# Ten pipeline stages of a transformer layer: from one program with barriers for each stage to one program per engine with running semaphore counts

### What is the reference?

```python
x = L0_attn_x                                   # (8, 512, 128)
xn = _layernorm(x)
s = _L0_attn_ref(xn, ...)                       # layernorm, 16 heads of 8, q and k normalised, softmax, out_w
g = _silu(_L0_ffn_ref(xn, ...))                 # top-1 routed experts, with capacity
x = x + s * g
xn = _layernorm(x)
s = _L1_attn_ref(xn, ...)                       # attention in segments of 64, with a memory
g = _silu(_L1_ffn_ref(xn, ...))                 # fp4-rounded gate, up and down projections of width 352
x = x + s * g

def _L0_attn_ref(x, ln_w, ln_b, qkv_w, qkv_b, out_w, out_b):
    h = (x - mu) / jnp.sqrt(var + EPS_LN) * ln_w + ln_b
    qkv = (h @ qkv_w.T + qkv_b).reshape(B, N, 3, NUM_HEADS, HEAD_DIM)
    ...
    q = q / jnp.maximum(jnp.linalg.norm(q, axis=-1, keepdims=True), EPS_NORM)
    k = k / jnp.maximum(jnp.linalg.norm(k, axis=-1, keepdims=True), EPS_NORM)
    attn = jax.nn.softmax(jnp.einsum('bhqd,bhkd->bhqk', q, k) * scale, axis=-1)
    out = jnp.einsum('bhqk,bhkd->bhqd', attn, v)
    ...
    return x + out @ out_w.T + out_b
```

### What was edited?

The loop and the ten blocks are replaced by one block, in which each engine runs its parts of all ten stages one after the other. There is no barrier and no clearing of semaphores between stages; instead every wait adds `was`, the count that the semaphore reached by the end of all earlier stages. Where the barrier had protected a buffer, a wait on its last user takes its place: a PSUM bank's next writer waits for that bank's last reader alone. The reset of the gather's DMA state is done once, behind the last stage.

```diff
+        Counts = namedtuple("Counts", type(s)._fields)
...
-        def stage(nxt, attn, prev, prev2):
-
+        flat_qk = qk[:].rearrange("p a t c -> p (a t c)")
+        flat_n = qk_n[:].rearrange("p a t c -> p (a t c)")
+
+        STAGES = ((0, False, None, None), (1, True, None, None), (2, True, 0, None),
+                  *((b + 3, True, b + 1, b) for b in range(BATCH - 3)),
+                  (None, True, BATCH - 2, BATCH - 3), (None, False, BATCH - 1, BATCH - 2), (None, False, None, BATCH - 1))
+
+        def counts(stages):
+
+            n = sum(nxt is not None for nxt, _, _, _ in stages)
+            a = sum(attn for _, attn, _, _ in stages)
+            p = sum(prev is not None for _, _, prev, _ in stages)
+            q = sum(prev2 is not None for _, _, _, prev2 in stages)
+            return Counts(
+                xn_in=n, stats_b=TT * n, moments_b=TT * n, var_b=n, rstd_b=n, h0_done=TT * n, h0_turned=n, h0_t_done=n,
+                qkv_done=TT * n, qkv_kept=2 * TT * n, squared=n, newton_done=12 * n, rnorm_done=n, scaled=n, high_done=2 * n,
+                low_done=2 * n, xn_biased=n,
+                qk_turned=GROUPS0 * a, qk_kept_act=2 * a, qk_kept_dve=2 * a, v_kept=a, scores_done=STEPS * a, exp_done=STEPS * a,
+                pv_done=STEPS // 2 * a, o_kept=GROUPS0 * a,
+                o_turned=(GROUPS0 - 1) * a + p, den_done=(GROUPS0 - 1) * a + p, on_done=(GROUPS0 - 1) * a + p,
+                x_in=16 * p, moe_in=2 * p, gathered=16 * TT * p, tanh_done=p, on_turned=p, on_t_done=p, proj_done=p, s0_done=p,
+                x1_steps=2 * p, x1_done=p, stats_c=TT * p, moments_c=TT * p, var_c=p, rstd_c=p, xn1_done=TT * p, xn1_turned=p,
+                xn1_t_done=p, x1_kept=p, xq_done=10 * p, xq_turned=p, xq_t_done=p,
+                gu_done=TT * q, gtanh_done=TT * q, gu_chain=TT * q, h_done=TT * q, hq_done=20 * q, hq_turned=3 * q,
+                hq_t_done=3 * q, down_done=2 * q, dtanh_done=q, ffn_done=q)
...
+        def wait_above(eng, done, n):
+            if n > 0:
+                eng.wait_ge(done, n)
+
+        def sync_stage(sp, was, nxt, attn, prev, prev2):
+
+            before = 1 if prev is not None else 0
+
+            if prev is not None:
+                wait_above(sp, s.x1_done, was.x1_done)
+                sp.dma_start(x_b[:], x_rows[bass.ds(prev, 1)].rearrange("b p a d -> p (b a) d")).then_inc(s.x_in, 16)
...
+        def tensor_stage(pe, was, nxt, attn, prev, prev2):
...
             def scores(pe, m):
                 g, kb, jp = m // 8, m // 2 % TT, m % 2
                 if m % 8 == 0:
-                    pe.wait_ge((s.qk_kept_dve, s.qk_kept_act)[g % 2], g // 2 + 1)
+                    pe.wait_ge((s.qk_kept_dve, s.qk_kept_act)[g % 2], (was.qk_kept_dve, was.qk_kept_act)[g % 2] + g // 2 + 1)
                 if m >= 2:
-                    pe.wait_ge(s.exp_done, m - 1)
+                    pe.wait_ge(s.exp_done, was.exp_done + m - 1)
...
+            if attn:
+                pe.wait_ge(s.low_done, was.low_done)
+                pe.wait_ge(s.high_done, was.high_done)
+                wait_above(pe, s.on_done, was.on_done)
+                turn_qk(pe, 0)
+                wait_above(pe, s.xq_t_done, was.xq_t_done)
+                wait_above(pe, s.ffn_done, was.ffn_done)
+                pe.wait_ge(s.qkv_kept, was.qkv_kept)
+                turn_qk(pe, 1)
+                wait_above(pe, s.exp_done, was.exp_done)
+                scores(pe, 0)
+                scores(pe, 1)
+                wait_above(pe, s.xn1_t_done, was.xn1_t_done)
+                turn_qk(pe, 2)
+                wait_above(pe, s.o_kept, was.o_kept)
+                turn_qk(pe, 3)
+            else:
+                wait_above(pe, s.o_kept, was.o_kept)
+                wait_above(pe, s.on_done, was.on_done)
+                wait_above(pe, s.xn1_t_done, was.xn1_t_done)
+                wait_above(pe, s.xq_t_done, was.xq_t_done)
+                wait_above(pe, s.ffn_done, was.ffn_done)
+            for m in range(STEPS):
...
+        def scalar_stage(act, was, nxt, attn, prev, prev2):
+
+            before = 1 if prev is not None else 0
+
+            for m in range(STEPS):
+                if m < 2 and attn:
+                    g = 2 * m + 1
+                    act.wait_ge(s.qk_turned, was.qk_turned + g + 1)
+                    act.activation(qk_t[:, g].rearrange("p a n -> p (a n)"), bank[QK_BANK[g]][:].bitcast(F16), ACT.Copy)\
+                       .then_inc(s.qk_kept_act, 1)
+                if attn:
+                    act.wait_ge(s.scores_done, was.scores_done + m + 1)
...
+        def gpsimd_stage(g, was, nxt, attn, prev, prev2):
+
+            before = 1 if prev is not None else 0
+
+            if nxt is not None:
+                g.wait_ge(s.var_b, was.var_b + 1)
+                g.tensor_tensor(rstd[:, 0, :], var_eps[:, 0, :], neg_half[:], ALU.pow).then_inc(s.rstd_b, 1)
...
-                    if prev is not None:
-
-                        g.wait_ge(s.gathered, 16 * TT)
-                        g.dma_reset(range(s.gathered.num, s.gathered.num + 1))
...
-            nc.all_engine_barrier(sems_to_clear=s_range)
-
-        stage(0, False, None, None)
-        stage(1, True, None, None)
-        stage(2, True, 0, None)
-        with nc.Fori(0, BATCH - 3) as b:
-            stage(b + 3, True, b + 1, b)
-        stage(None, True, BATCH - 2, BATCH - 3)
-        stage(None, False, BATCH - 1, BATCH - 2)
-        stage(None, False, None, BATCH - 1)
...
+                wait_above(v, s.xn_biased, was.xn_biased)
+                v.tensor_copy(xn_b[:], of_batch(xn_all, nxt)).then_inc(s.xn_in, 1)
+                v.wait_ge(s.xn_in, was.xn_in + 1)
+                moments_of(v, 0, xn_b, s.stats_b, s.moments_b, s.var_b, was.moments_b)
...
+                v.wait_ge(s.proj_done, was.proj_done + 1)
+                wait_above(v, s.xn_biased, was.xn_biased)
...
+        with nc.Block() as block:
+            @block.sync
+            def _(sp):
+                for k, what in enumerate(STAGES):
+                    sync_stage(sp, counts(STAGES[:k]), *what)
+
+            @block.tensor
+            def _(pe):
+                for k, what in enumerate(STAGES):
+                    tensor_stage(pe, counts(STAGES[:k]), *what)
+
+            @block.scalar
+            def _(act):
+                for k, what in enumerate(STAGES):
+                    scalar_stage(act, counts(STAGES[:k]), *what)
+
+            @block.gpsimd
+            def _(g):
+                for k, what in enumerate(STAGES):
+                    gpsimd_stage(g, counts(STAGES[:k]), *what)
+                g.wait_ge(s.gathered, 16 * TT * BATCH)
+                g.dma_reset(range(s.gathered.num, s.gathered.num + 1))
+
+            @block.vector
+            def _(v):
+                for k, what in enumerate(STAGES):
+                    vector_stage(v, counts(STAGES[:k]), *what)
+        nc.all_engine_barrier(sems_to_clear=s_range)
         layer0.close()
         middle.close()
```

More of the change, by code:

```diff
@@ L760, in part_views, with moments_of @@
             return src, all_parts[:, :, 0:4:2, :], all_parts[:, :, 1:4:2, :]
-        def moments_of(v, n, src, stats_done, moments_done, var_done):
+        def moments_of(v, n, src, stats_done, moments_done, var_done, was):
             for i in range(TT):
@@ new lines, in tensor_stage @@
+            for m in range(STEPS):
+                if attn and m + 2 < STEPS:
+                    scores(pe, m + 2)
+                if attn and m in VALUES_FIRST:
+                    values(pe, m)
+                if m == 0 and prev is not None:
+                    turn_o(pe, GROUPS0 - 1)
+                if m == 12 and prev is not None:
+                    pe.wait_ge(s.on_done, was.on_done + 1)
+                    if prev2 is not None:
+                        pe.wait_ge(s.h_done, was.h_done + TT)
+                    elif attn:
+                        pe.wait_ge(s.qk_kept_dve, was.qk_kept_dve + 2)
+                    for i in range(TT):
+                        mm = pe.transpose(bank[7][:, i * P:(i + 1) * P], on[:, i, :], ident[:])
+                    mm.then_inc(s.on_turned, 1)
+                if m == 12 and nxt is not None:
+                    if prev2 is not None:
+                        pe.wait_ge(s.h_done, was.h_done + TT)
+                    elif attn:
+                        pe.wait_ge(s.qk_kept_act, was.qk_kept_act + 1)
+                    for i in range(TT):
+                        pe.wait_ge(s.h0_done, was.h0_done + i + 1)
+                        mm = pe.transpose(bank[6][:, i * P:(i + 1) * P], h0[:, i, :], ident[:])
+                    mm.then_inc(s.h0_turned, 1)
+                if m == 14 and prev is not None:
+                    pe.wait_ge(s.on_t_done, was.on_t_done + 1)
+                    for i in range(TT):
+                        mm = pe.matmul(bank[7][:, i * P:(i + 1) * P], on_t[:, i * P:(i + 1) * P], out_t[:],
+                                       start=True, stop=True)
```

(204 more changed lines are left out.)

384 lines of the change are left out of this document (66 added, 318 removed).

### Where does the old version spend its time?

How to read it: one execution, slowest core, us unless ns; L and a number is a source line. 1 busy time by engine, 2 the same in 40 slices (tenths; PEclk the granted TensorE clock), 3 DMA queues, 4 the chain that set the end, 5 groups by cost and what they waited for, 6 DMA issues and landing times. The chain is left out here.

```text
span 1386.3 us, 35685 instructions
## 1 busy us (share of the span) xinstructions
PE 1154.6 (83%) x14369; PEld 696.2 (50%) x14369; DVE 860.1 (62%) x2181; ACT 805.9 (58%) x1337; POOL 224.7 (16%) x238
## 2 busy tenths in 40 slices
PE   6539979377888988889895488999999999999986
PEld 5326767222233333333333245666666666666665
DVE  6771131324676868677576616777777777777785
ACT  1203334078777778677682135766666667676774
POOL 3006200102011120102101001212121212121221
PEclk9999999688898989899897589999999999999999
DMA  9301301000000000000000023322222222222220
GB/s 268 89 0 40 82 19 32 17 1 15 1 15 11 4 14 0 14 8 7 15 1 15 0 48 87 71 67 67 67 66 67 68 68 68 67 67 67 67 54 8
DMA packets 179553, 60.46 MB, mean 44 GB/s; under 512 B 145256, under 2 KB 176338, under 8 KB 179408
## 3 DMA queue, kind: packets, MB, share of 16 engines
q1 hardware_dynamic: 177360, 54.71, 16.0%
q0 software_dynamic: 2048, 3.71, 0.9%
HBM read 33.30 MB, written 25.56 MB: 42 GB/s over the span
## 5 line engine op out<-in xcount | busy, mean ns | idle before, releaser
L970 ACT ACTIVATE probs<-ps 128x1024 f32<-128x1024 f32 x256 | 252.6, 1029 | 23.9 <-PE ps L808 23.6
L822 PE MATMUL ps<-probs,v_aug 128*32 128x512 f32 x1024 | 148.7, 655 | 1.4 <-ACT probs L970 1.4
L1571 POOL TENSOR_TENSOR att<-att,att_mem 128x512 f32<-128x512 f32 x56 | 71.6, 1278 | 383.8 <-DVE att_mem L1635 383.8
L808 PE MATMUL ps<-qk_t 32*128 32x512 f16 x512 | 100.1, 412 | 24.8 <-ACT probs L970 22.6
L500 ACT ACTIVATE x<-ps,b_t 128x512 f32<-128x512 f32 (+2 forms) x88 | 50.3, 585 | 100.3 <-PE ps L446 99.1
L808 PEld LDWEIGHTS ps<-qk_t 32*128 32x128 f16 x512 | 23.3, 92 | 157.9 <-ACT probs L970 85.7
L1518 ACT ACTIVATE att_t<-ps 64x256 f32<-64x256 f32 x256 | 96.1, 375 | 10.0 <-PE ps L1434 5.3
L1523 ACT ACTIVATE prob<-prob 128x512 f32<-128x512 f32 x64 | 40.4, 631 | 82.4 <-DVE prob L1607 82.4
L1344 PE MATMUL ps<-xn_t_all,wq_t 128*64 128x256 f32 x512 | 70.3, 396 | 8.8 <-ACT att_t L1518 3.6
L1535 ACT ACTIVATE sk<-ps 128x512 f32<-128x512 f32 x64 | 38.2, 597 | 67.6 <-PE ps L1363 67.2
L1603 DVE TENSOR_REDUCE smax<-ps 128x8 f32<-128x512 f32 x64 | 44.2, 690 | 51.3 <-PE ps L1357 50.6
(11 more groups left out here) (272 smaller groups left out, 2424.0 us busy)
## 6 DMA issues: line engine op xcount, KB each, us to landing
vd<-v_stage SPq DMA_DIRECT2D x256, 64.0 KB, 2.0
v_rows<-vd SPq DMA_DIRECT2D x256, 64.0 KB
xs<-zeros SPq DMA_DIRECT2D x1, 2240.0 KB, 10.5
rows<-xs SPq DMA_DIRECT2D x7, 320.0 KB, 4.8
ys<-rows SPq DMA_DIRECT2D x7, 320.0 KB, 2.5
x<-in_L_attn_x SPq DMA_DIRECT2D x8, 256.0 KB, 4.8
x_b<-in_L_attn_x SPq DMA_DIRECT2D x8, 256.0 KB, 2.8
out<-x_all SPq DMA_DIRECT2D x32, 64.0 KB, 1.9
```

The source lines that it names most:

```text
L808: mm = pe.matmul(bank[2 * (m % 2) + k], qk_t[rows_j, g, 1, kb * P:(kb + 1) * P], qk_t[rows_j, g, 0, :], start=True, stop=True)
L822: mm = pe.matmul(bank[4][32 * j:32 * j + 32, :], v_aug[:, kb, g * HG + j, :], probs0[:, (m - 1 + j // 2) % 4, j % 2 * TOK:(j % 2 + 1) * TO ...
L970: act.activation(probs0[:, m % 4, :], ps[:, 2 * (m % 2):2 * (m % 2) + 2, :].rearrange("p a n -> p (a n)"), ACT.Exp, scale=SCALE0).then_inc ...
L1571: g.tensor_tensor(att[:, m % 2], att[:, m % 2], att_mem[:], ALU.add).then_inc(a.att_done, 1)
```

### How fast was the old version?

| what | value |
|---|---|
| median time | 1382.83 us |
| profiled execution: time, span | 1387.98 us, 1386.3 us |
| mean granted TensorE clock | 0.927 |
| TensorE matmul (PE) busy | 1154.6 us (83%) |
| VectorE (DVE) busy | 860.1 us (62%) |
| ScalarE (ACT) busy | 805.9 us (58%) |
| GpSimd (POOL) busy | 224.7 us (16%) |
| exponentials of the first layer, 256 of them | 252.6 us, 1029 ns each |

### What happened to the run time?

Change in run time: -1.6%.

The changed kernel takes 1359.11 us (1357.13 to 1362.02) against 1382.34 us, a ratio of 0.9835 with a 95% interval of 0.981 to 0.9859: 1.65% faster, clear of noise. The forecast was 1361 us, 1351 to 1369. The profiled execution took 1362.02 us with a span of 1360.2 us, 26.1 us less than before; the mean granted clock went from 0.927 to 0.942. The profiled execution before was a long one: 1387.98 us, where 40 other executions of that kernel lie between 1374.31 and 1385.79 us with a mean clock of 0.934.

A forecast was written before the change was run, and what follows sets the result against it. The prediction took the TensorE to ScalarE chain to bound the stages where the change acts. It counted 16.5 us saved from stops and 5 us from the clock, giving 1361 us, range 1351 to 1369.

The forecast's parts named there:

- What bounds the stages: Attention stages: the TensorE to ScalarE chain binds, ScalarE working 44 and TensorE 52 of about 59 us; the change leaves it alone.
- Stops: Between stages: TensorE's barrier waits go, 13.8 + 3.4 + 1.0 = 18.2 us, counted as 16.5 after some 0.2 us per boundary.
- The clock gives 5 us of a possible 12: Five loop stages: without the 2.1 us pause some falls to TensorE's lower clock should not come; about 12 us possible, 5 taken.
- the loop body laid out five times might be dearer to fetch: Loop stages: each engine might pay 4 us a stage more to fetch, ending near 1388 us; chance of slower 0.03.
- steadier work might bring the lower clock for longer: TensorE's clock: steadier work might keep it low for longer, ending near 1388 us; chance of slower 0.03.

### Why was the prediction right?

The main cause of the measured 21 to 23 us is that TensorE no longer stands still between the stages, and this pays twice: about 15 us are the stops themselves (TensorE's standing between a stage's last value products and the next stage's first transposes), and about 7 us are a TensorE clock that is low for a shorter time after them. With only the barriers put back the kernel took 1373.9 us, 14.8 us more than the changed one. With no barrier, but TensorE left idle for 2 us at each boundary, it took 1383.6 us, and the whole gain was gone.

The size of both is read from executions. The 94 timed or profiled executions of eight kernels show, within one kernel, 0.79 us (standard error 0.06) of time for each 0.001 of mean granted clock. The clock went from 0.9341 to 0.9425, 8.4 thousandths, so 6.7 us; of the 21.5 us between the mean spans 14.8 us are left for the stops and all else. The division is an estimate: taken from one kernel alone the 0.79 is anything from 0.5 to 1.1 in those with six executions or more, which would make the clock's part 4 to 10 us. In the profiled executions the five middle stages became 19.15 us shorter. The stops in them were 2.12 + 2.10 + 2.10 + 2.08 + 1.96 = 10.4 us, so 8.8 us are left for the slower matmuls; the clock's part is larger here because the profiled execution before had a clock of 0.927, below that kernel's mean of 0.934.

That it is the idle time, and not the barrier, which lowers the clock, was shown with two kernels that delay TensorE by about 2 us (3.3 to 3.5 us where added transposes met the lower clock) between the stages, and have no barrier. With TensorE idle in that time, while ScalarE made copies, the kernel took 1383.6 us at a mean clock of 0.931, no better than before the change; with TensorE doing transposes nobody needs it took 1366.2 us at 0.948. The idle kernel also has all of a stage's waits moved ahead of its first transposes; that alone, with 0.8 us of idling, left 1359.9 us and a clock of 0.9455. These windows are 8 us around one boundary of each, the idle one first, length and TensorE's busy time in front, clock third from the right:

```profile
605.86:613.86 8.00, 5.94 (x48) 3.94 (x48) 3.27 (x7) 4.28 (x7) 0.00 (x0) 0.58 0.01 2
```
```profile
602.20:610.20 8.00, 5.54 (x76) 3.81 (x73) 4.74 (x9) 3.96 (x6) 0.00 (x0) 1.00 0.01 2
```

They are the clearest pair. Of the seven such windows the idle kernel has six at 0.50 to 0.61 and one at 1.00, the busy one has four at 1.00 and three at 0.79. The changed kernel, with no delay, has one at 1.00, four at 0.79 and two at 0.57 and 0.60.

The Trainium skill, "TensorE: Matmul & The Clock Gate", Part 1, says that the low level is the default state and that activity releases the throttle. By that rule the two kernels should part as they did, and the trace agrees (0.58 and 1.00 in these windows).

Point by point:

- *What bounds the stages: TensorE and ScalarE filling each other's gaps, work unchanged.* Right. ScalarE is busy 43.8 to 44.1 us in each middle stage before and after, VectorE 44.3 to 44.7 us. VectorE has a part in it too: of TensorE's waits in the changed kernel 25.7 us are for ScalarE's exponentials, but 12.8 us for VectorE's xq.
- *Stops: 18.2 us on the path, less 0.2 us for each handing over, so 16.5 us.* Right in sum. The seven stops of 13.8 us went altogether and their handing over cost nothing; the next stage's transposes start while the last value products drain. At the last two boundaries a stop stayed, 0.72 us for ScalarE's copy of bank 4 and 0.89 us for its copy of xq, so they gave 0.98 and 0.77 us instead of 1.7 each. With 1.0 us at the first stage that makes 16.6 us taken away, of which the time shows 14.8 us.
- *The clock gives 5 us of a possible 12, as some falls do not come.* The size came near, 6.7 us, in part by luck, because the manner was wrong: in the profiled execution six of the seven boundaries still have their fall. It begins between the start of TensorE's wait of 2 us for xq (the rounded input of the gated network) and some 1.5 us after the end of that wait, which the change left in place. It is shorter. The time at the lower level was 51 us in the five middle stages and is 20 us.
- *Where the clock gave nothing.* It was not counted that a stage can lose too. The ninth stage, which has no attention and leaves TensorE idle for half of its time, took 37.39 us and takes 37.82 us, although the stop at its end is shorter by 0.8 us: the clock came back about 5 us later in it, and its matmuls took 21.09 us instead of 19.21 us. Before and then after, length first, then TensorE's busy time:

```profile
732.74:770.13 37.39, 19.21 (x76) 12.65 (x77) 28.41 (x61) 6.44 (x12) 5.24 (x5) 0.66 0.05 13
```
```profile
705.36:743.18 37.82, 21.09 (x76) 14.53 (x77) 28.52 (x61) 6.44 (x12) 5.24 (x5) 0.63 0.03 7
```

- *The other side: the loop body laid out five times might be dearer to fetch.* It is not. With only the loop written out and the barriers kept the kernel took 1383.8 us, ratio 1.0008 (0.9982 to 1.0034), and the changed kernel's instruction queues moved only slightly more, 115 and 47 packets instead of 104 and 41.
- *The other side: steadier work might bring the lower clock for longer.* The reverse was measured: the kernel with the most TensorE work, the one with added transposes, had the highest clock, 0.948.

The new waits for single banks are the part of the change that did least for the time. With all waits moved ahead of a stage's first turn, TensorE stood 0.81 us at each of seven boundaries, 5.7 us, and the kernel took 1359.9 us against 1359.1 us (medians; by means it is 2.4 us slower), with a clock of 0.9455 against 0.9425. Corrected by 0.79 us a thousandth the mean would be about 5 us slower at equal clock.

With the barriers put back the mean clock was that of the kernel before, and the kernel still 6.7 us faster than it; its stops are 3.2 us shorter, and the rest isn't explained. What stays open besides: why stops of 0.8 us left the clock as high as no stop at all, or higher, while stops of 1.45 us lowered it to 0.9345 and stops of 2 us to 0.931, and what starts the short falls that are left. With the last value products moved ahead of the transposes of xq, which shortens the wait there, the kernel took 1356.3 us, but three of the seven boundaries still had their fall.

### What carries over to other kernels?

Price a barrier between stages twice: by the wait on the sequencer that stands ahead of TensorE's first instruction, and by the matmul time of the next 10 us (about as long as the clock stayed low after a boundary in the kernel before) against that of the same work at the higher clock. Where TensorE must wait anyway, a delay in which it works can be cheaper than one of the same length in which it rests (1366.2 against 1383.6 us here); with no delay at all the kernel was faster still. Compare kernels like this by several executions and their clocks: 9 us at the lower level in one stage were worth 2.7 us, and one program's executions differed by up to 18 us, of which 0.79 us a thousandth puts some 13 us down to the clock.

### What was not expected of the hardware?

- 18 us of useless transposes between the stages cost 7 us, while the clock rose from 0.9425 to 0.948.
- Leaving TensorE idle 0.81 us at seven boundaries cost 1 to 2 us in all (0.8 us by medians, 2.4 us by means, executions from 1356.7 to 1368.8 us), and about 2 us at eight cost 24.5 us, far from proportional.
- Executions of the same program with the loop written out ran from 1372.6 to 1390.3 us, in step with mean clocks of 0.941 to 0.924.
